# Top-100 attention: the mask addition of three of four tile pairs on GpSimd instead of VectorE

**Profile.** How to read it: one execution, slowest core, us unless ns; L and a number is a source line. 1 busy time by engine, 2 the same in 40 slices (tenths; PEclk the granted TensorE clock), 3 DMA queues, 4 the chain that set the end, 5 groups by cost and what they waited for, 6 DMA issues and landing times. The chain is left out here.

```text
span 2745.9 us, 41131 instructions
## 1 busy us (share of the span) xinstructions
PE 2251.8 (82%) x11650; PEld 1888.2 (69%) x11650; DVE 1849.6 (67%) x7260; ACT 1338.4 (49%) x3978; POOL 258.6 (9%) x449
## 2 busy tenths in 40 slices
PE   7567767776677677775589999998999799999999
PEld 3456666665566566664467777777888688888888
DVE  3389999999999999999656666663444233333333
ACT  2588778777877787886223323321111122222222
POOL 0100000000000000000012122110000011111110
PEclk9866767666776676665599999999999799999999
DMA  4000000000000000000200000000000000000000
GB/s 110 0 1 1 1 1 1 1 0 1 1 1 1 1 1 1 1 1 1 70 1 0 0 0 0 0 2 1 0 0 1 1 4 7 6 6 6 6 6 10
DMA packets 8919, 17.27 MB, mean 6 GB/s; under 512 B 1910, under 2 KB 7772, under 8 KB 8284
## 3 DMA queue, kind: packets, MB, share of 16 engines
q1 hardware_dynamic: 5920, 12.28, 1.7%
q10 hardware_dynamic: 2848, 3.46, 0.4%
HBM read 12.27 MB, written 3.07 MB: 6 GB/s over the span
## 5 line engine op out<-in xcount | busy, mean ns | idle before, releaser
L940 ACT ACTIVATE late<-arena,late 125x250 bf16<-125x250 f32 x1152 | 562.8, 500 | 57.3 <-DVE late L1255 57.3
L1490 DVE TENSOR_TENSOR pair<-pair,arena 128x500 f32<-128x500 f32 x192 | 172.8, 906 | 356.0 <-PE bank L731 298.9
L596 PE MATMUL bank<-w_ident,late 125*125 125x125 f32 x768 | 194.5, 397 | 225.4 <-DVE late L1368 225.2
L610 PEld LDWEIGHTS bank<-vaug,late 125*125 125x125 f32 x1536 | 266.0, 253 | 129.7 <-ACT late L950 117.1
L610 PE MATMUL bank<-vaug,late 125*125 125x17 f32 x1536 | 257.4, 305 | 89.1 <-ACT late L950 89.1
L596 PEld LDWEIGHTS bank<-w_ident,late 125*125 125x125 f32 x768 | 153.4, 279 | 238.3 <-DVE late L1368 237.8
L576 PE MATMUL bank<-late 128*125 128x251 f32 x768 | 289.6, 518 | 22.9 <-POOL late L438 20.8
L731 PE MATMUL bank<-late,pair 128*125 128x192 f32 x1536 | 274.9, 332 | 0.2 <-DVE pair L1490 0.2
L731 PEld LDWEIGHTS bank<-late,pair 128*125 128x125 f32 x1536 | 246.6, 187 | 30.8 <-issue 21.2
L1035 ACT ACTIVATE pair<-bank 128x500 f32<-128x500 f32 x192 | 104.0, 585 | 294.2 <-PE bank L709 273.7
L940 ACT ACTIVATION_READ_ACCUMULATOR late<-arena,late 125x1 f32 x1152 | 228.1, 198 | 0.0
(11 more groups left out here) (171 smaller groups left out, 4478.7 us busy)
## 6 DMA issues: line engine op xcount, KB each, us to landing
out_h<-osb ACTq DMA_DIRECT2D x16, 187.5 KB
late<-in_d SPq DMA_DIRECT2D x1, 2304.0 KB, 13.8
arena<-in_frames SPq DMA_DIRECT2D x1, 1562.5 KB
late<-in_d SPq DMA_DIRECT2D x1, 1536.0 KB, 7.3
w_b_d<-in_b_d SPq DMA_DIRECT2D x1, 1152.0 KB
w_a_qk<-in_a_qk SPq DMA_DIRECT2D x1, 768.0 KB
w_b_g<-in_b_g SPq DMA_DIRECT2D x1, 768.0 KB
w_b_u<-in_b_u SPq DMA_DIRECT2D x1, 768.0 KB
```

What stands on the lines that cost most here:

```text
L596: ins = pe.transpose(bank[4][0:P, kh * N + half * P:kh * N + half * P + P], p_sb[:, s % 2, half, kh * P:kh * P + P], ident[0:P, 0:P])
L610: ins = pe.matmul(bank[5][0:P, at:at + VW], pT[:, s % 2, kh, half * P:half * P + P], vaug[:, p, kh, UH * g + s, :], start=kh == 0, stop=kh ...
L940: ins = sc.activation(junk[:, t, :], s_sb[:, ub, t, 0:N], ACT.Sign, bias=thr[:, (n_par(u) + k + 1) % 2, k, t:t + 1], scale=-1.0, accum_out ...
L1490: dv.tensor_tensor(hid[:, s % 2, :, :], gl[:, s % 2, :, :], c, ALU.mult).then_inc(hid_set[1], 1)
```

**Old kernel.**

| | before |
|---|---|
| time, median of 3 (us) | 2747.17 |
| lowest, highest (us) | 2743.49, 2749.01 |
| profiled execution: own time, span (us) | 2747.71, 2745.9 |
| VectorE (DVE) busy of the span | 1849.6 us, 67% |
| TensorE (PE) busy | 2251.8 us, 82% |
| ScalarE (ACT) busy | 1338.4 us, 49% |
| GpSimd (POOL) busy | 258.6 us, 9% |

**Computes.**

```python
def _L0_attn_ref(x, w_qkv, w_proj, b_proj):
    ...
    attn = jnp.einsum('bhnd,bhmd->bhnm', q, k) * SCALE
    kth = jax.lax.top_k(attn, TOPK)[0][..., -1:]
    attn = jnp.where(attn >= kth, attn, -jnp.inf)
    attn = jax.nn.softmax(attn, axis=-1)
    out = jnp.einsum('bhnm,bhmd->bhnd', attn, v)
    ...
```

**Change tried.** GpSimd adds the mask to the scores for the second, third and fourth tile pair of a unit and writes the sums to a buffer of its own (`works`); VectorE still does it for the first pair. Both additions are now plain: the last count writes the mask already multiplied by -2^119, by a scalar_tensor_tensor with a tile of that constant (`down`) as the second input, and its sum is scaled back where the ranks are made. GpSimd begins after VectorE has passed the rare full search (`full_set`); VectorE waits for each pair's sum (`work_set`) and does one-element memsets as carriers of the waits. GpSimd's pad copies of a period come behind its additions.

```diff
--- before.py
+++ after.py
@@ -40,6 +40,7 @@
 EPS_RELU = 1e-3
 ALPHA = 1.702
 LIMIT = 7.0
+DOWN = -2.0 ** 119
 BIG = 3.0e38
 CH = 2 * N
 NCH = B * N // CH
@@ -207,7 +208,7 @@
         st6 = sb("st6", [P, 2, 6])
         mvb = sb("mvb", [P, 2, 2])
         hb = sb("hb", [P, 2, C])
-        carrier = sb("carrier", [128, 8])
+        carrier = sb("carrier", [128, 12])
         mv = [sb(f"mv{i}", [P, G, 2]) for i in range(4)]
         std = sb("std", [P, G, 1])
         rstd = [sb(f"rstd{i}", [P, G, 1]) for i in range(4)]
@@ -222,6 +223,8 @@
         qk = own([128, 2, 2, N + 1], late)
         qz = own([128, 2, UH, N], late)
         work = own([P, 2, N], late)
+        down = sb("down", [P, N])[:]
+        works = own([P, UH - 1, 2, N], late)
         e_sb = own([P, UH, 2, N], late)
         p_sb = own([P, 2, 2, N], late)
         pT = own([P, 2, 2, N], late)
@@ -315,6 +318,7 @@
         signs_set = [sem(f"signs_set{i}") for i in range(3)]
         bad_set, bad_ps, bad_read = sem("bad_set"), sem("bad_ps"), sem("bad_read")
         full_step = sem("full_step")
+        full_set, work_set = sem("full_set"), sem("work_set")
         e_set, p_set = sem("e_set"), sem("p_set")
         pt_ps, pt_set, pv_ps = sem("pt_ps"), sem("pt_set"), sem("pv_ps")
 
@@ -440,8 +444,24 @@
 
             a_pad(unit(0, 0, 0, 0))
 
+            def a_masks(u):
+
+                n, ub = u[3:]
+                m = n_par(u)
+                pool.wait_ge(full_set, n + 1)
+                ge(pool, p_set, UH * n)
+                pool.wait_ge(qz_set, min(n + 6, UNITS) if isinstance(n, int) else n + 6)
+                pool.tensor_tensor(carrier[0:1, 3:4], carrier[0:1, 2:3], carrier[0:1, 2:3], ALU.add)
+                for s in range(1, UH):
+                    pool.tensor_tensor(works[:, s - 1], s_sb[:, ub, 2 * s:2 * s + 2, 0:N],
+                                       mk[:, m, 2 * s:2 * s + 2, :], ALU.add).then_inc(work_set, 1)
+
             def a_period(b, g, p):
+                if unit(b, g, p, 5):
+                    a_masks(unit(b, g, p, 5))
                 if unit(b, g, p, -1):
+                    if unit(b, g, p, 5):
+                        pool.wait_ge(work_set, (UH - 1) * (unit(b, g, p, 5)[3] + 1))
                     a_pad(unit(b, g, p, -1))
 
             periods(pool, a_period)
@@ -1268,14 +1288,14 @@
                         dv.wait_ge(step_set, n + 3)
                         carry(6)
                     for t in (2 * two, 2 * two + 1):
-                        short.mark(dv.tensor_scalar(mk[:, m, t, :], s_sb[:, ub, t, 0:N],
-                                                    thr[:, (m + 4) % 2, 3, t:t + 1], None, ALU.is_ge, ALU.add,
-                                                    accum_out=above[:, t:t + 1]))
+                        short.mark(dv.scalar_tensor_tensor(mk[:, m, t, :], s_sb[:, ub, t, 0:N],
+                                                           thr[:, (m + 4) % 2, 3, t:t + 1], down,
+                                                           ALU.is_ge, ALU.mult, accum_out=above[:, t:t + 1]))
 
                 def ranks():
                     short.wait()
-                    short.mark(dv.tensor_scalar(off[:, 0, :], above, -1.0, TOPK - 1.0 - mid, ALU.mult, ALU.add))
-                    short.mark(dv.tensor_scalar(rank[:, m, :], above, -1.0, TOPK - 1.0, ALU.mult, ALU.add))
+                    short.mark(dv.tensor_scalar(off[:, 0, :], above, -1.0 / DOWN, TOPK - 1.0 - mid, ALU.mult, ALU.add))
+                    short.mark(dv.tensor_scalar(rank[:, m, :], above, -1.0 / DOWN, TOPK - 1.0, ALU.mult, ALU.add))
 
                 def squares():
                     short.wait()
@@ -1321,9 +1341,11 @@
                         at = (TOPK - 1) % 8
                         full.link(dv.tensor_scalar(mk[:, m, bass.ds(t, 1), :].rearrange("p o n -> p (o n)"),
                                                    s_sb[:, ub, bass.ds(t, 1), 0:N].rearrange("p o n -> p (o n)"),
-                                                   m8[:, at:at + 1], None, ALU.is_gt))
+                                                   m8[:, at:at + 1], DOWN, ALU.is_gt, ALU.mult))
                     full.start()
                     full.link(dv.memset(rank[:, m, :], 0.0))
+                ge(dv, full_set, n)
+                dv.memset(carrier[0:1, 8:9], 0.0).then_inc(full_set, 1)
 
             def nothing():
 
@@ -1338,20 +1360,24 @@
                     return
                 n, ub = u[3:]
                 m = n_par(u)
-                top.mark(dv.scalar_tensor_tensor(work, mk[:, m, 2 * s:2 * s + 2, :], -BIG,
-                                                 s_sb[:, ub, 2 * s:2 * s + 2, 0:N], ALU.mult, ALU.add))
+                masked = works[:, s - 1] if s else work
+                if s == 0:
+                    top.mark(dv.tensor_tensor(work, s_sb[:, ub, 0:2, 0:N], mk[:, m, 0:2, :], ALU.add))
+                else:
+                    dv.wait_ge(work_set, (UH - 1) * n + s)
+                    top.mark(dv.memset(carrier[0:1, 8 + s:9 + s], 0.0))
                 after_mask()
                 top.wait()
                 for half in (0, 1):
-                    top.mark(dv.max(m16[:, half, 0:8], work[:, half, :]))
+                    top.mark(dv.max(m16[:, half, 0:8], masked[:, half, :]))
                 after_max()
                 for half in (0, 1):
                     top.wait(but=1)
-                    top.mark(dv.match_replace(work[:, half, :], m16[:, half, 0:8], work[:, half, :], -BIG))
+                    top.mark(dv.match_replace(masked[:, half, :], m16[:, half, 0:8], masked[:, half, :], -BIG))
                 after_replace()
                 for half in (0, 1):
                     top.wait(but=1)
-                    top.mark(dv.max(m16[:, half, 8:16], work[:, half, :]))
+                    top.mark(dv.max(m16[:, half, 8:16], masked[:, half, :]))
                 after_max2()
                 for half in (0, 1):
                     t = 2 * s + half
@@ -1388,7 +1414,7 @@
             normalise(0, 0, 0)
 
             top.start()
-            for x, v in ((thr, 0.0), (signs, 0.0), (ends, 1.0)):
+            for x, v in ((down, DOWN), (thr, 0.0), (signs, 0.0), (ends, 1.0)):
                 top.mark(dv.memset(x, v))
             top.wait()
```

**Estimate beforehand.** The prediction took VectorE to set the pace of the attention units. Per unit it summed -1.7 us saved, +2.5 us of waits and +0.4 us for the count to +1.2 us, about +55 us: 2800 us, range 2695 to 2880.

**After the run.** New time over old: 1.0317, so slower.

| | before | after |
|---|---|---|
| time, median of 4 runs each (us) | 2747.38 | 2833.88 |
| lowest, highest (us) | 2743.49, 2749.01 | 2832.03, 2836.87 |
| after / before, 95% interval | | 1.0317 [1.0301, 1.0333] |
| VectorE busy (us) | 1849.6 | 1931.3 |
| GpSimd busy (us) | 258.6 | 448.0 |

The account below looks back on a forecast made before the run.

Parts of the forecast that it names:

- the sum: Attention units: saving, waits and count together, -1.7 + 2.5 + 0.4 = +1.2 us a unit, about +55 us.
- three mask additions off VectorE save 1.7 us a unit, net of four tiny memsets: VectorE, each unit: three 671 ns additions removed (2.01 us), memsets of about 0.25 us added; -82 us over 48 units.
- waits of 2.0 to 3.1 us, 2.5 as the middle: Start of each unit: GpSimd's three additions make VectorE's addition, predicated copies and small two-input operations wait 2.0 to 3.1 us.
- The estimate of one addition, 1.04 us: GpSimd: one mask addition of 500 elements, two inputs read in turn, takes 1.04 us; three take 3.1 us.
- the count meets the pad copies, 0.4 us: VectorE's count, now with two SBUF inputs, can meet GpSimd's four pad copies: about 0.4 us more a unit.

**Why the prediction was right, and which terms were off.**

**What was forecast and what came.** The forecast was 2800 us (2695 to 2880), slower, because GpSimd's additions would hold VectorE; 2833.9 us was measured, 3.2% above before. The direction and the mechanism were right, and the sum was too small: +1.2 us a unit was forecast, +1.80 measured.

**The main cause.** VectorE is busy 377 to 380 us of every 400 in this stage, so whatever lengthens its instructions lengthens the kernel. GpSimd's three additions of a unit (1.05 us each, 3.16 us in a row) start together with VectorE's small operations and its own addition at the start of the unit. The two engines hold each other off for whole instructions: VectorE's addition, 0.67 us of work, was recorded at 3.80 us where it met all three, at 2.33 us in the mean. With GpSimd's additions taken out and all else left, the kernel took 2697.4 us, so they cost 136.5 us, 2.84 us a unit. The same additions put into the old kernel, with nobody reading them, cost 144 us. With two of the three moved beside a VectorE maximum of 2.2 us, which they don't disturb (2.27 us against 2.23), the kernel took 2737.5 us, 96 us less than the changed kernel, by the place alone.

**Step: three mask additions off VectorE save 1.7 us a unit, net of four tiny memsets.** It was sized too high, the largest part of the miss. The plain addition is as long as the fused one, 671 ns. But with GpSimd's additions taken out and the rest of the change kept, the kernel gained only 50 us, 1.05 us a unit. Of the gap, the new count explains 12 us (it cost that much alone), so the saving net of the memsets and waits was near 62 us, 1.3 us a unit. About half of the missing 0.4 us is in how the sum read the addition: its record of 0.67 us overlaps the next one. In the start of a unit at 640.7 us it starts at 643.86 and the next operation at 644.45, 0.59 us later; over forty units of the trace of before the mean is 0.59 us too. So three additions gave back 1.78 us and not 2.01. The rest would be in the four memsets and their waits, which was not split further. The one-element GpSimd operations that stayed in that run are no likely cause: VectorE's addition kept its 670 ns beside them, and it was they that grew, to 312 ns in the mean from 183 ns for such an operation in the trace of before.

**Step: waits of 2.0 to 3.1 us, 2.5 as the middle.** The mechanism held and the range too; the middle was too low by 0.34 us. The estimate of one addition, 1.04 us, held (1.05 us). The prediction gave no reason for its middle. It counted VectorE's addition, its predicated copies and its small two-input operations as exposed; the small operations on 24 columns that open a unit have one input and are held as well (1.10 us for one that took 0.17 before), and at times VectorE's addition waits through all three of GpSimd's. So only a tenth of GpSimd's 3.16 us was free: the cost was 2.84 us. With copies of 0.56 us each in their place (1.68 us in a row) it was 1.5 us, so for work that reads SBUF the price goes with the length of GpSimd's work: 89% of it for the copies and 90% for the additions. Memsets, which have no SBUF input, cost less, 0.78 us for 1.41 us in a row.

**Step: the count meets the pad copies, 0.4 us.** With the new count alone the kernel took 1.0045 [1.0031, 1.0059] of before, 0.24 us a unit. The pad copies went from 397 to 448 ns and the count from 465 to 495. The step holds in kind, at a little over half its size. Of the 0.6 us a unit by which the sum fell short, the saving makes 0.4 and the waits 0.34; the count, 0.16 us cheaper than forecast, took a part of that back.

**What the Trainium skill says of it.** Behind these rows stands the Trainium skill's page SBUF — State Buffer, section Who interferes with whom. By it a VectorE instruction with two SBUF inputs contends with a GpSimd instruction that reads SBUF, through a shared read interface, for a whole instruction; tensor_scalar and copy can enter a mode with both ports and contend as well, but not the form that writes out its accumulator; and tensor_reduce never contends on this chip. The trace agrees on all that it can show: the addition at 3.80 us, the 24-column tensor_scalar at 1.10 us, the old count (with an accumulator) beside pad copies of 397 ns and the new one beside copies of 448 ns, the maximum at 2.27 us. The page also states that whoever issues first gets the pair and the other fully blocks. In the records of a start of a unit at 723.7 us GpSimd's one-element carrier was first and VectorE's addition second, and yet GpSimd's three additions, recorded later still, all ended before it. There the measurement decides: an engine that waits does not always get its turn at the end of the other's instruction.

**What stays open.** Which engine wins when both wait varies from unit to unit (3.16 us for GpSimd's three in some, 3.60 us in one of the run with unread additions, where the engines took turns), and no run here sets it. Whether memsets on GpSimd hold the end of a two-input VectorE operation by themselves is open too; most of its 0.67 us passed beside them. About 0.2 us a unit of the saving that did not come is not traced to its cause.

**What to carry to other kernels.**

Before work moves from VectorE to GpSimd, list what VectorE runs in the same microseconds, not how idle GpSimd is: GpSimd was 6.5% busy in this stage, and giving it 3.2 us a unit took 2.8 us from the full engine, more than the 1.8 us that the work taken off had cost it. If the work must be on GpSimd, release it beside a long one-input reduction of VectorE (here the maximum over eight tiles); that one shift turned 3.2% slower into 0.4% faster (0.9963 [0.9951, 0.9976] of before). A second SBUF input added to a VectorE operation can draw it into the same exclusion even where its own length hardly changes.

**What the runs showed of the hardware.**

- VectorE operations on 24 columns with one SBUF input can be held as long as those with two: 0.93 to 1.17 us beside a GpSimd addition, and up to 3.30 us (the longest in the changed kernel) through all three, 0.17 to 0.18 us otherwise. A small operation costs as much in a collision as a large one.
- In a hold the waiting instruction is recorded as busy: VectorE's busy share was 94 to 95% before and after, while it did 8% fewer instructions (1638 against 1772 in 400 us). The share alone doesn't tell work from standing still; the mean of a group does.
- The record of one VectorE instruction overlaps that of the next: an addition is recorded at 0.67 us, and the next operation starts 0.59 us after it. A saving summed from such records comes out too high.
- GpSimd's addition of 500 float32 and bfloat16 elements took 1.05 us, its copy of 500 elements 0.56 us and its memset 0.47 us, each in a row of three.
- VectorE's maximum over 2,000 columns and two of GpSimd's additions ran side by side, 2.27 and 2.14 us, with hardly a loss on either. Beside GpSimd's memsets an addition of VectorE ended 0.07 us after the last memset; beside GpSimd's copies, 0.5 us after the last copy.
